# Attention and a mixture of experts on one core: the expert stage in groups of 32 slots, four experts to a tile, two tiles to a step

## The chip, the cores and the metric

The kernel runs on one core of a Trainium2 chip, in one launch. The metric is the device time of that core in microseconds (us); lower is better. Engines are named as in the profile: PE (TensorE), DVE (VectorE), ACT (ScalarE), POOL (GpSimd) and SP (SyncE, which here only issues DMAs).

## The reference

```python
# x, ctx: (8, 128, 256) fp32; 32 query heads in 8 groups of keys and values
x = x + xattn(layernorm(x), ctx, ctx, Wq, Wk, Wv, Wfc, bfc)
# then, on the layernorm of x (n = 1024 tokens of 256):
logits = flat @ Wr.T + 0.5 * (task_dist @ affinity.T)          # 64 experts
_, topk_idx = top_k(logits + router_bias, 4)
topk_scores = softmax(logits) at topk_idx, divided by their sum + 1e-8
g = einsum('nd,edf->enf', flat, Wg); u = einsum('nd,edf->enf', flat, Wu)   # 256 -> 64 per expert
hw = silu(g) * u * combine.T
out = einsum('enf,efd->nd', hw, Wd)                              # 64 -> 256
out = out + two shared experts of width 256 on every token
x = x + out
```

All data is fp32. Each of the 1024 tokens goes to 4 of the 64 experts, so there are 4096 pairs of token and expert, spread unevenly, as the router draws them.

## The kernel before

The first 165 us hold attention, the shared experts and the router, and the change leaves them as they are but for sizes. What it rewrites is the **expert stage** behind them.

The 4096 pairs are laid into **slots**. Each expert owns one group of `GROUP` = 64 slots, and experts with more tokens get further groups, which are handed out at run time. A **tile** is 128 slots, so two groups: tile g of the first `STATIC` = 32 tiles holds experts 2g and 2g+1, and 32 `DYNAMIC` tiles hold the further groups. That is `GRPS` = 64 tiles. POOL scatters the normalised rows of the tokens into `x_slots` in HBM by 32 indirect DMAs (L525), one for each batch of 128 tokens and choice k. The tiles are then worked through, and POOL gathers the results from `y_slots` (L541, four indirect DMAs per batch) for DVE to add them up with their weights (`combine`, L1072).

For one tile g the work is this chain, every link of which is one function on one engine:

- SP loads 128 rows into `xt` (L404); PE turns them in two 128x128 transposes (`turn_slots`, L1103); ACT copies them to `xTs` (`slots_turned`, L693).
- PE multiplies with gate and up weights (`slots_gate_up`, L1464): two chunks of the 256 inputs, each for the two experts, 64 slots stationary and 128 columns moving. The outputs of the two experts lie at partitions 0 to 63 and 64 to 127. ACT takes the silu (`slots_silu`, L698), DVE the product (`slots_hidden`, L1053), written twice side by side.
- PE turns the hidden rows (`turn_hidden`, again L1103), ACT copies them (`hidden_turned`, L703), PE multiplies with the down weights (`slots_down`, L1485), DVE copies the result (`slots_out`, L1061), and SP stores it to `y_slots` (L408).

The engines run this as a software pipeline written out by hand: in round t PE turns tile t, does gate and up of tile t-1, turns the hidden rows of tile t-2, and multiplies down tile t-3. Semaphores are the only order between engines; every engine is strictly in its program's order.

All 64 experts' weights lie in SBUF in `w_all`, a block of 384 columns each. Static tiles read them there. For a dynamic tile the expert is known only at run time, so its block is copied to a fixed place first, with a register holding the offset: the first group's by DVE (`first_weights`, L1066), the second's by POOL (`second_weights`, L533), into five places each, so up to five tiles ahead. Each of the two engines loads its 32 offsets by one register load (`TENSOR_LOAD`) from the tile `erow` ahead of its loop (L1082 and L546), while POOL still scatters. `COMBINE_AT` says after which rounds DVE adds up a batch.

An fp32 matmul stands in the trace as two records, a transpose as one. `bank` is PSUM, `after_wlo`, `after_whi` and `after_sil` are SBUF places reused in this stage.

Of the kernel before, what the change touches and what calls it, by code (L numbers as in the profile page):

```python
# [18 lines left out]
P = 128  # L19
# [52 lines left out]

COMBINE_AT = tuple(t for t in (STATIC + 4 * (b + 1) + 9 for b in range(B)) if t < GRPS + 3)

# [6 lines left out]
def build(nc, x, ctx, Wq, Wk, Wv, Wfc, bfc, Wr, rbias, aff, W1, b1, W2, b2, Wg, Wu, Wd, Sg, Su, Sd,  # L81
# [3 lines left out]
    with ExitStack() as stack:  # L85
# [36 lines left out]
        def carve(name, begin):  # L122
# [14 lines left out]
        of_w = carve("before_w", w_at + 4 * FIRST_EXPERTS * BLOCK)  # L137
        wqT = sb("wqT", [P, NC * D])
# [48 lines left out]
        x2n = sb("x2n", [P, D])  # L187
        x2hi = sb("x2hi", [P, NC, TOK], F32R)
# [11 lines left out]
        x_tiles = 4  # L200
        xt_all = sb("xt_all", [P, x_tiles * D])
        xt = [xt_all[:, i * D:(i + 1) * D] for i in range(x_tiles)]
# [16 lines left out]
        sm = of_raw(B * E)  # L219
        lg = sb("lg", [P, B, E])  # L220
# [20 lines left out]
        erow = sb("erow", [1, 2 * DYNAMIC], I32)  # L241
# [8 lines left out]

        of_hi = carve("after_whi", whi_at)
        of_lo = carve("after_wlo", wlo_at)
# [3 lines left out]
        of_sil = carve("after_sil", sil_at)  # L256
        w_copy = [[of_sil(BLOCK) for i in range(5)] for q in range(2)]
        ysb = [of_lo(D) for i in range(3)]
        xTs = [of_lo(D) for i in range(2)]
        sil2 = [of_lo(F) for i in range(2)]  # L260
        h2 = [of_lo(P) for i in range(2)]
        hTs = [of_lo(P) for i in range(2)]
# [9 lines left out]
        xt_in = [sem(f"xt_in{i}") for i in range(4)]  # L272
# [22 lines left out]
        g_const, g_xb, g_ln, g_clear, g_wlo, g_x2, g_zero, g_copy = (  # L295
            sem(f"g_{n}") for n in ("const", "xb", "ln", "clear", "wlo", "x2", "zero", "copy"))
# [30 lines left out]
        def wait(eng, s, value):  # L327

            if isinstance(value, int) and value <= 0:
                return  # L330
            eng.wait_ge(s, value)

# [4 lines left out]
        def _(sp):  # L337
# [63 lines left out]
            def load_slots(g):  # L401
                i = g % x_tiles
                wait(sp, pe_x, g - x_tiles + 1)
                sp.dma_start(xt[i][:], x_slots[g * P:(g + 1) * P, :]).then_inc(xt_in[i], 16)  # L404

            def store_slots(g):
                sp.wait_ge(v_y, g + 1)
                sp.dma_start(y_slots[g * P:(g + 1) * P, :], ysb[g % 3]).then_inc(y_stored[g % 3], 16)  # L408
# [6 lines left out]
            for t in range(-3, GRPS + 3):  # L415
                if 0 <= t + 3 < GRPS:
                    load_slots(t + 3)
                if 0 <= t - 3:
                    store_slots(t - 3)
                if t in COMBINE_AT:  # L420
                    store_out(COMBINE_AT.index(t))
            for b in range(len(COMBINE_AT), B):
                store_out(b)
# [4 lines left out]
        def _(pool):  # L428
# [99 lines left out]
            def second_weights(g):  # L528
                if g == STATIC:
                    pool.wait_ge(pe_D, SHARED_STEPS)  # L530
                    pool.wait_ge(v_su, SHARED_STEPS)
                wait(pool, pe_y, g - 4 if g >= STATIC + 5 else 0)
                nc.gpsimd.tensor_copy(w_copy[1][g % 5], w_all[:, bass.ds(at[g - STATIC], BLOCK)]).then_inc(g_copy, 1)  # L533

            def gather(b):
                last = STATIC + (DYNAMIC // B) * (b + 1)
                for i in range(3):
                    pool.wait_ge(y_stored[i], 16 * ((last - i + 2) // 3))
# [6 lines left out]
            pool.wait_ge(v_gate, gate_step("offsets in a row"))  # L545
# [4 lines left out]
            for g in range(STATIC, GRPS + 10):  # L550
                if g < GRPS:
                    second_weights(g)
# [6 lines left out]
        def _(act):  # L559
# [145 lines left out]
            for t in range(GRPS + 2):  # L705
                if t < GRPS:
                    slots_turned(t)
# [811 lines left out]
```

## Time and profile before

| what | us |
|---|---|
| median of 3 runs (353.23 to 359.46) | 355.12 |
| the profiled execution | 355.22 |
| its span, first to last instruction | 353.3 |
| PE busy (77%) | 271.4 |
| DVE busy (59%) | 209.2 |
| ACT busy (45%) | 157.8 |
| POOL busy (33%) | 118.2 |
| last scatter starts | 208.9 |
| first matmul of the expert stage | 213.4 |
| last matmul of the expert stage ends | 338.2 |

The span is what lies between the first and the last instruction; the time is 1.9 us more. Busy shares are means over stages of very different kinds, so the rows below are taken by stretch.

### The profile page before, as it was taken

Reading aid. Unit: us, or ns where it says so; the run is one execution under the profiler, and the core shown is the slowest. Engines: PE = TensorE matmul, PEld = TensorE weight load, DVE = VectorE, ACT = ScalarE, POOL = GpSimd, SP = SyncE. Lnnn points to the kernel's source line nnn. Section 1 sums busy time; section 2 is a strip of 40 time slices with the busy share of each in tenths; the row PEclk is TensorE's granted clock in tenths of the full one; section 3 lists DMA queues with packets and bytes.
Section 4 is the critical chain, followed back from the end, with each engine's and each line's share of the span. In section 5 each row is a group of like instructions: output and inputs, shape, how many; then the busy total and the mean of one; then the engine's idle time right before and its main releaser. Section 6 shows DMA issues by size and latency. Waiting matters only on the chain.

```text
span 353.3 us, 6809 instructions
## 1 busy us (share of the span) xinstructions
PE 271.4 (77%) x2129; PEld 187.2 (53%) x2129; DVE 209.2 (59%) x568; ACT 157.8 (45%) x428; POOL 118.2 (33%) x219
## 2 busy tenths in 40 slices
PE   3689999999998999985080008999999988698710
PEld 2456667676755688874070005666666655355400
DVE  4477888787884343659959001444445758568552
ACT  2447977786776436110060004555555544234300
POOL 5346231222022210000777780000000376667552
PEclk9999999999999999899565555999999999769855
DMA  6802043673387769993122223455555467657542
GB/s 198 252 15 76 2 142 120 216 239 115 125 179 176 174 153 226 239 218 68 74 104 104 105 90 107 148 152 164 162 154 164 152 200 211 185 159 192 163 124 84
DMA packets 62572, 52.40 MB, mean 148 GB/s; under 512 B 4612, under 2 KB 60488, under 8 KB 62536
## 3 DMA queue, kind: packets, MB, share of 16 engines
q1 hardware_dynamic: 59464, 43.57, 44.7%
q0 software_dynamic: 3072, 8.39, 7.7%
q8 instruction: 18, 0.29, 0.4%
q14 instruction: 18, 0.15, 0.1%
HBM read 29.92 MB, written 22.02 MB: 147 GB/s over the span
## 4 chain that ended last, share of the span: by engine, by line
PE 58%; POOL 10%; DMA 9%; DVE 9%; issue 7%; POOLq 2%; ACT 2%; SPq 2%; ACTq 0%; DVEq 0%
PE bank L1103 14%; PE bank L1464 9%; POOL x_slots L525 7%; PE bank L1147 6%; PE bank L1485 6%; DMA xt_all<-x_slots 5%; PE bank L1222 5%; PE bank L1202 4%; PE bank L1212 4%; PE bank L1107 3%; POOL after_whi L541 2%; DMA before_wlo<-in_L_xattn_Wfc 2%; PE bank L1338 2%; POOLq L546 2%; DVE xb_all L1072 2%
## 5 line engine op out<-in xcount | busy, mean ns | idle before, releaser
L1053 DVE TENSOR_TENSOR after_wlo<-bank,after_wlo 128x128 f32<-128x128 f32 x64 | 18.6, 291 | 66.9 <-ACT after_wlo L698 66.9
L1103 PE MATMUL bank<-ident,xt_all 128*128 128x128 f32 x128 | 33.6, 346 | 30.0 <-DMA xt_all<-x_slots 29.9
L693 ACT ACTIVATE after_wlo<-bank 128x256 f32<-128x256 f32 x64 | 24.6, 384 | 65.3 <-PE bank L1103 65.1
L744 DVE TENSOR_REDUCE mx<-bank 128x4 f32<-128x512 f32 x64 | 41.8, 685 | 11.6 <-PE bank L1202 10.7
L604 ACT ACTIVATE before_w<-bank 128x512 f32<-128x512 f32 x64 | 38.2, 617 | 15.0 <-PE bank L1212 14.9
L525 POOL DMA_INDIRECT x_slots<-x_all,idx x28 | 28.2, 1007 | 47.1 <-DVE wqT L955 38.9
L1103 PEld LDWEIGHTS bank<-ident,xt_all 128*128 128x128 f32 x128 | 20.2, 207 | 41.9 <-DMA xt_all<-x_slots 31.8
L533 POOL COPY after_sil<-w_all 128x384 f32 x32 | 15.9, 519 | 73.0 <-PE bank L1485 72.9
L541 POOL DMA_INDIRECT after_whi<-y_slots,idx x32 | 31.5, 984 | 17.2 <-DMA y_slots<-after_wlo 9.5
L1061 DVE COPY after_wlo<-bank 128x256 f32<-128x256 f32 x64 | 27.1, 424 | 9.2 <-PE bank L1485 3.6
L1202 PE MATMUL bank<-before_w,before_w 128*128 128x512 f32 x64 | 27.9, 460 | 2.7 <-ACT before_w L598 1.4
L1212 PE MATMUL bank<-before_w,before_w 128*128 128x512 f32 x64 | 27.5, 435 | 1.3 <-ACT before_w L604 1.0
L1464 PE MATMUL bank<-after_sil,after_wlo 128*64 128x128 f32 x256 | 23.2, 307 | 5.7 <-POOL after_sil L533 5.7
L698 ACT ACTIVATE after_wlo<-bank 128x64 f32<-128x64 f32 x64 | 14.3, 223 | 23.1 <-PE bank L1464 23.1
L1147 PE MATMUL bank<-x2hi,whi_all 128*128 128x512 f32 x32 | 14.0, 436 | 13.3 <-DVE hh L766 13.3
L1103 PE MATMUL bank<-ident,after_wlo 128*128 128x128 f32 x64 | 22.2, 346 | 0.8 <-DVE after_wlo L1053 0.8
L1464 PE MATMUL bank<-w_all,after_wlo 128*64 128x128 f32 x256 | 22.4, 299 | 0.0
L581 ACT ACTIVATE hhi<-hh 128x512 fp32r<-128x512 f32 x8 | 5.0, 630 | 36.9 <-DVEq L768 36.9
L442 POOL TENSOR_TENSOR terms<-stats 128x2 f32<-128x2 f32 (+1 forms) x10 | 2.0, 200 | 56.0 <-DVE stats L722 56.0
L1072 DVE SCALAR_TENSOR_TENSOR xb_all<-after_whi,wk,xb_all 128x256 f32<-128x256 f32 x32 | 15.5, 485 | 8.3 <-DMA after_whi<-y_slots,idx 7.5
L1464 PEld LDWEIGHTS bank<-after_sil,after_wlo 128*64 128x64 f32 x256 | 14.9, 147 | 10.4 <-issue 4.6
L703 ACT ACTIVATE after_wlo<-bank 128x128 f32<-128x128 f32 x64 | 17.7, 277 | 4.6 <-PE bank L1103 2.9
(198 smaller groups left out, 591.9 us busy)
## 6 DMA issues: line engine op xcount, KB each, us to landing
x_slots<-before_sil SPq DMA_DIRECT2D x8, 1024.0 KB, 6.0
xt_all<-x_slots SPq DMA_DIRECT2D x64, 128.0 KB, 2.3
y_slots<-after_wlo SPq DMA_DIRECT2D x64, 128.0 KB, 1.9
w_all<-in_L_ffn_Wg SPq DMA_DIRECT2D x8, 512.0 KB, 5.5
w_all<-in_L_ffn_Wu SPq DMA_DIRECT2D x8, 512.0 KB, 7.1
w_all<-in_L_ffn_Wd SPq DMA_DIRECT2D x16, 256.0 KB, 6.9
out<-xb_all SPq DMA_DIRECT2D x8, 128.0 KB, 2.4
x_all<-in_x SPq DMA_DIRECT2D x1, 896.0 KB, 5.2
```

The source lines that it names most:

```text
L525: nc.gpsimd.indirect_dma_start(out=x_slots[:], out_offset=bass.IndirectOffsetOnAxis(ap=idx[:, b * TOPK + k:b * TOPK + k + 1], axis=0), in_ ...
L541: nc.gpsimd.indirect_dma_start(out=got[b % 3][:, k * D:(k + 1) * D], out_offset=None, in_=y_slots[0:last * P], in_offset=bass.IndirectOffs ...
L604: nc.scalar.activation(Pr[g], ST_ps[g % 2][:], exp, scale=SCALE).then_inc(a_exp, 1)
L693: nc.scalar.activation(xTs[g % 2], XT_ps[g % 2][:, 0:D], copy).then_inc(a_xs, 1)
L744: nc.vector.tensor_reduce(mx[par][:, J * g:J * g + J], S_ps[g % 2][:].rearrange("p (j t) -> p j t", j=J), AX_X, ALU.max).then_inc(v_max, 1)
L1061: nc.vector.tensor_copy(ysb[g % 3].rearrange("p (h d) -> p h d", h=NC), Y_ps[:].rearrange("p (h d) -> p h d", h=NC)[:, :, 0:P]).then_inc(v ...
L1072: ins = nc.vector.scalar_tensor_tensor(out=rows, in0=got[b % 3][:, k * D:(k + 1) * D], scalar=wk[:, b * TOPK + k:b * TOPK + k + 1], in1=ro ...
L1103: return nc.tensor.transpose(out_, in_, ident[0:k, 0:k])
L1147: ins = mm(out_, w(c), r(c), start=(first and i == 0), stop=(last_ and i == n_ - 1))
L1202: mm(S_ps[i % 2][:], qT[o][:, i * T:(i + 1) * T], kT[o][:, G * SG * T:(G + 1) * SG * T], start=True, stop=True).then_inc(pe_S, 1)
L1212: mm(ST_ps[g % 2][:], kT[odd][:, g * T:(g + 1) * T], qT[odd][:, G * J * T:(G + 1) * J * T], start=True, stop=True).then_inc(pe_ST, 1)
L1464: last = mm(GU_ps[g % 2][q * GROUP:(q + 1) * GROUP, 0:P].rearrange("p (m f) -> p m f", m=2), xTs[g % 2][:, c * P + q * GROUP:c * P + (q + ...
```

## The change

`GROUP` goes from 64 to 32 slots. Four groups (`PER`) lie side by side in a tile of 128 slots, so the 64 experts' own groups fill 16 static tiles in place of 32; there are 32 dynamic tiles as before, now with 128 groups (`NGROUPS`) in place of 64. That makes 48 tiles (`GRPS`), worked in 24 steps of two tiles (`TS`): 8 static, 16 dynamic. The zeroed and scattered `x_slots` is 6144 rows in place of 8192.

Every instruction of ACT and DVE and every transfer of SP now covers two tiles; PE's gate-up and down products run for four groups of 32 slots each. The pipeline has two stages in place of four: in step t, PE does gate and up of step t, the down product of t-1, turns the slots of t+2 and turns the hidden rows of t. A dynamic step needs 8 blocks copied (`PIECES`), into four sets (`SETS`). DVE copies 2 of them, ACT 3, POOL 3 in the first eight dynamic steps (`LATE` = 8); from then on DVE 3, ACT 4, POOL 1. ACT loads its offsets inside its loop: three register loads after the silu of step 1, four more after the silu of step 14. The bounds assertions on the offsets are dropped.

```diff
-GROUP = 64
-STATIC = E // 2
+GROUP = 32
+PER = P // GROUP
+STATIC = E // PER
 DYNAMIC = 32
 GRPS = STATIC + DYNAMIC
+NGROUPS = DYNAMIC * PER
 SLOTS = GRPS * P
+TS = 2
+STEPS, FIRST_STEP = GRPS // TS, STATIC // TS
+DSTEPS = STEPS - FIRST_STEP
+SETS = 4
+PIECES = TS * PER
...
-COMBINE_AT = tuple(t for t in (STATIC + 4 * (b + 1) + 9 for b in range(B)) if t < GRPS + 3)
+BY_VECTOR, BY_SCALAR, BY_POOL = (0, 1), (2, 3, 4), (5,)
+LATE = DSTEPS // 2
+LATE_SCALAR, LATE_VECTOR = 6, 7
+def last_step(b):
+    return FIRST_STEP + TS * (b + 1) - 1
+def vector_pieces(d):
+    return BY_VECTOR + ((LATE_VECTOR,) if d >= LATE else ())
+def scalar_pieces(d):
+    return BY_SCALAR + ((LATE_SCALAR,) if d >= LATE else ())
+def pool_pieces(d):
+    return BY_POOL + ((LATE_SCALAR, LATE_VECTOR) if d < LATE else ())
+COMBINE_AT = {last_step(b) + 5: b for b in range(B)}
...
+        def offsets_of(engine, j, lo, hi):
+            return nc.values_load_multi_w_load_instructions(
+                erow[0:1, j * DSTEPS + lo:j * DSTEPS + hi], engines=[engine], min_val=0, max_val=(E - 1) * BLOCK,
...
+            def load_slots(k):
+                wait(sp, pe_x, k - 1)
+                sp.dma_start(xt[k % 2].rearrange("p (a d) -> p a d", a=TS), rows_of(x_slots, k)).then_inc(xt_in[k % 2], 16)
+            for t in range(STEPS + 4):
+                if t < STEPS:
+                    load_slots(t)
+                if 0 <= t - 4:
+                    store_slots(t - 4)
+                if t - 5 in COMBINE_AT:
+                    store_out(COMBINE_AT[t - 5])
...
+            def pool_weights(d):
+                wait(pool, pe_y, FIRST_STEP + d - SETS + 1 if d >= SETS else 0)
+                for j in pool_pieces(d):
...
+            gathers = {last_step(b) + 4: b for b in range(B)}
+            for t in range(FIRST_STEP, last_step(B - 1) + 5):
+                if t < STEPS:
+                    pool_weights(t - FIRST_STEP)
+                if t in gathers:
+                    gather(gathers[t])
...
+            slots_turned(0)
+            slots_turned(1)
+            for t in range(STEPS):
+                slots_silu(t)
+                if t == 1:
+                    act.wait_ge(v_gate, gate_step("weights of the slots"))
+                    act.wait_ge(pe_D, SHARED_STEPS)
+                    load_offsets(0, LATE)
+                    for k in range(E // 8):
+                        act.wait_ge(w_in[k], 64)
+                d = t + 2 - FIRST_STEP
+                if d == LATE:
+                    load_offsets(LATE, DSTEPS)
+                mine = scalar_pieces(d) if 0 <= d < DSTEPS else ()
+                for j in mine[:2]:
+                    scalar_weights(d, j)
+                if t + 2 < STEPS:
+                    slots_turned(t + 2)
+                for j in mine[2:]:
+                    scalar_weights(d, j)
+                hidden_turned(t)
...
+            for t in range(STEPS + 1):
+                if t < STEPS:
+                    slots_hidden(t)
+                if 0 <= t - 1:
+                    slots_out(t - 1)
+                if 0 <= t + 2 - FIRST_STEP < DSTEPS:
+                    vector_weights(t + 2 - FIRST_STEP)
+                if t in COMBINE_AT:
+                    combine(COMBINE_AT[t])
...
+                for a in range(TS):
+                    for c in range(NC):
+                        for q in range(PER):
+                            slots = (c * TS + a) * P + q * GROUP
+                            last = mm(GU_ps[k % 2][group(q), a * P:(a + 1) * P].rearrange("p (m f) -> p m f", m=2),
+                                      xTs[k % 2][:, slots:slots + GROUP],
...
+                for a in range(TS):
+                    for h in range(NC):
+                        for q in range(PER):
+                            f = slice(h * F, (h + 1) * F)
+                            last = mm(Y_ps[group(q), h * 512 + a * P:h * 512 + (a + 1) * P],
+                                      hTs[k % 2][f, a * P + q * GROUP:a * P + (q + 1) * GROUP],
...
+            turn_slots(0)
+            turn_slots(1)
+            for t in range(STEPS + 1):
+                if t < STEPS:
+                    slots_gate_up(t)
+                if 0 <= t - 1:
+                    slots_down(t - 1)
+                if t + 2 < STEPS:
+                    turn_slots(t + 2)
+                if t < STEPS:
+                    turn_hidden(t)
```

On PE, one round of a static tile before: gate and up, the hidden rows turned, down, and the next slots turned.

```order
L1464 MATMUL bank<-w_all,after_wlo_93 64x128 [waits v_h2,a_xs]
L1464 MATMUL bank<-w_all,after_wlo_93 64x128 x3
L1103 MATMUL bank<-ident,after_wlo_98 128x128 [waits a_hT,v_h2]
L1485 MATMUL bank<-w_all,after_wlo_99 64x128 [waits v_y,a_hT]
L1485 MATMUL bank<-w_all,after_wlo_99 64x128 x3
L1103 MATMUL bank<-ident,xt_all 128x128 [waits a_xs,xt_in0]
L1103 MATMUL bank<-ident,xt_all 128x128
```

And one step of two static tiles now, in the same stretch (L1560 is gate and up, L1584 down, L1194 the transposes):

```order
L1560 MATMUL bank<-w_all,after_wlo_85 32x128 [waits w_in2,v_h2,a_xs]
L1560 MATMUL bank<-w_all,after_wlo_85 32x128 x15
L1584 MATMUL bank<-w_all,after_wlo_90 32x128 [waits v_y,a_hT]
L1584 MATMUL bank<-w_all,after_wlo_90 32x128 x15
L1194 MATMUL bank<-ident,xt_all 128x128 [waits a_xs,xt_in0]
L1194 MATMUL bank<-ident,xt_all 128x128 x3
L1194 MATMUL bank<-ident,after_wlo_87 128x128 [waits a_hT,v_h2]
L1194 MATMUL bank<-ident,after_wlo_87 128x128
```

Eleven instructions for a tile have become 38 for two: 16 gate-up, 16 down, six transposes, each kind now in one run.

On ACT, around a dynamic tile before (L693 slots, L698 silu, L703 hidden rows):

```order
L703 ACTIVATE after_wlo_100<-bank 128x128 [waits pe_y,pe_hT]
L693 ACTIVATE after_wlo_93<-bank 128x256 [waits pe_gu,pe_x]
L698 ACTIVATE after_wlo_96<-bank 128x64 [waits v_h2,pe_gu]
L703 ACTIVATE after_wlo_99<-bank 128x128 [waits pe_y,pe_hT]
L693 ACTIVATE after_wlo_94<-bank 128x256 [waits pe_gu,pe_x]
```

And now, at step 14, where the second set of offsets is loaded (L756 silu, L774 a weight copy and its register instruction, L751 slots, L763 hidden rows):

```order
L763 ACTIVATE after_wlo_90<-bank 128x256 [waits pe_y,pe_hT]
L756 ACTIVATE after_x_190496_91<-bank 128x128 [waits v_h2,pe_gu]
L384 TENSOR_LOAD erow x4
L774 ISA [waits pe_y]
L774 ACTIVATE after_sil_93<-w_all 128x384
L774 ISA
L774 ACTIVATE after_sil_94<-w_all 128x384
L751 ACTIVATE after_wlo_85<-bank 128x512 [waits pe_gu,pe_x]
```

The register loads and the copies stand between the silu and the copies that PE waits for.

## Rows read from the trace of the kernel before

**Rows 1.** Stretches: us; busy PE, PEld, DVE, ACT, POOL (records); PE clock, DMA share, GB/s.

```profile
213.40:220.40 7.00, 6.90 (x43) 4.15 (x43) 0.88 (x3) 3.93 (x10) 0.00 (x0) 0.52 0.33 98
220.40:267.40 47.00, 47.00 (x540) 30.53 (x536) 20.40 (x57) 24.74 (x84) 0.00 (x0) 1.00 0.51 155
267.40:305.50 38.10, 34.03 (x385) 21.87 (x386) 25.49 (x70) 18.07 (x61) 19.69 (x28) 1.00 0.62 182
305.50:315.70 10.20, 8.97 (x65) 4.96 (x62) 5.21 (x13) 2.65 (x9) 6.09 (x9) 0.50 0.52 157
...
338.20:353.30 15.10, 0.00 (x0) 0.00 (x0) 5.26 (x12) 0.00 (x0) 4.96 (x6) 0.50 0.32 97
```

**Rows 2.** Chain of waits, one static tile (start, us, what).

```profile
222.53 0.59 PE bank L1464 x8
223.11 0.26 PE bank L1103
223.38 0.38 PE bank L1485 x8
223.75 0.44 PE bank L1103 x2
```

**Rows 3.** Chain of waits in attention: matmuls of 32 output rows at four positions.

```profile
85.55 1.00 PE bank L1222 x8
```

**Rows 4.** Records running in two short pieces after a wait of PE.

```profile
302.92:302.97 0.05, 0.02 (x3) 0.05 (x3) 0.05 (x1) 0.05 (x1) 0.05 (x1) 1.00 0.87 164
302.97:303.03 0.06, 0.06 (x4) 0.06 (x8) 0.06 (x2) 0.06 (x1) 0.06 (x1) 1.00 1.96 341
```

**Rows 5.** Groups of instructions with their shapes: busy us, mean ns, idle before.

```profile
L693 ACT ACTIVATE after_wlo<-bank 128x256 f32<-128x256 f32 x64 | 24.6, 384 | 65.3 <-PE bank L1103 65.1
L703 ACT ACTIVATE after_wlo<-bank 128x128 f32<-128x128 f32 x64 | 17.7, 277 | 4.6 <-PE bank L1103 2.9
L604 ACT ACTIVATE before_w<-bank 128x512 f32<-128x512 f32 x64 | 38.2, 617 | 15.0 <-PE bank L1212 14.9
L581 ACT ACTIVATE hhi<-hh 128x512 fp32r<-128x512 f32 x8 | 5.0, 630 | 36.9 <-DVEq L768 36.9
L1061 DVE COPY after_wlo<-bank 128x256 f32<-128x256 f32 x64 | 27.1, 424 | 9.2 <-PE bank L1485 3.6
L1018 DVE TENSOR_TENSOR xb_all<-bank,xb_all 128x512 f32<-128x512 f32 x4 | 2.6, 684 | 0.0
L1066 DVE COPY after_sil<-w_all 128x384 f32 x32 | 15.5, 484 | 0.0
L1072 DVE SCALAR_TENSOR_TENSOR xb_all<-after_whi,wk,xb_all 128x256 f32<-128x256 f32 x32 | 15.5, 485 | 8.3 <-DMA after_whi<-y_slots,idx 7.5
L541 POOL DMA_INDIRECT after_whi<-y_slots,idx x32 | 31.5, 984 | 17.2 <-DMA y_slots<-after_wlo 9.5 <-issue 6.4 <-PE bank L1485 1.2
L533 POOL COPY after_sil<-w_all 128x384 f32 x32 | 15.9, 519 | 73.0 <-PE bank L1485 72.9
```

**Rows 6.** DVE's register load, its copies' register instructions and spread (ns, start us).

```profile
L1082 DVEq TENSOR_LOAD <-erow x1: 2753/2753/2753, 194.7 to 194.7; - x1
L1066 DVEq FUSED_REGOPS  x32: 46/46/52, 267.1 to 330.1; - x32
L1066 DVE COPY after_sil<-w_all x32: 350/425/1273, 267.4 to 330.8; 128x384 f32 x32
```

**Rows 7.** Chain of waits in the dynamic tiles: a late load and two cold products.

```profile
302.68 5.84 DMA xt_all<-x_slots
...
309.26 1.05 PE bank L1464 x8
310.73 0.64 PE bank L1485 x8
```

**Rows 8.** DMA issues over the span (KB each, median us to landing).

```profile
xt_all<-x_slots SPq DMA_DIRECT2D x64, 128.0 KB, 2.3
```

**Rows 9.** Timeline, one of POOL's gathers in the tail (start, us, what, idle before).

```profile
343.90 0.94 POOL L541 DMA_INDIRECT after_whi<-y_slots,idx  x1 [0.30 <-issue]
```

More of the change, by code:

```diff
@@ L71, with copies @@
 LN_STEPS = 7
-COMBINE_AT = tuple(t for t in (STATIC + 4 * (b + 1) + 9 for b in range(B)) if t < GRPS + 3)
+BY_VECTOR, BY_SCALAR, BY_POOL = (0, 1), (2, 3, 4), (5,)
[9 more added lines that the diff above has]
+    return BY_POOL + ((LATE_SCALAR, LATE_VECTOR) if d < LATE else ())
+def copies(pieces, d):
+    return sum(len(pieces(i)) for i in range(d + 1))
+COMBINE_AT = {last_step(b) + 5: b for b in range(B)}
 def gate_step(name):
@@ L543, in gather @@
                         in_offset=bass.IndirectOffsetOnAxis(ap=idx[:, b * TOPK + k:b * TOPK + k + 1], axis=0)).then_inc(got_in[b % 3], 16)
-            pool.wait_ge(v_gate, gate_step("offsets in a row"))
-            at = nc.values_load_multi_w_load_instructions(
-                erow[0:1, DYNAMIC:2 * DYNAMIC], engines=[mybir.EngineType.Pool], min_val=0, max_val=(E - 1) * BLOCK)[1]
+            pool.wait_ge(v_gate, gate_step("weights of the slots"))
+            pool.wait_ge(pe_D, SHARED_STEPS)
+            at_pool, at_six, at_seven = (offsets_of(mybir.EngineType.Pool, j, 0, n_)
+                                         for j, n_ in ((BY_POOL[0], DSTEPS), (LATE_SCALAR, LATE), (LATE_VECTOR, LATE)))
             for k in range(E // 8):
                 pool.wait_ge(w_in[k], 64)
-            for g in range(STATIC, GRPS + 10):
-                if g < GRPS:
-                    second_weights(g)
-                b = (g - STATIC - 6) // 4 - 1
-                if (g - STATIC - 6) % 4 == 0 and 0 <= b:
-                    gather(b)
+            gathers = {last_step(b) + 4: b for b in range(B)}
[4 more added lines that the diff above has]
+                    gather(gathers[t])
         @block.scalar
@@ new lines, in hidden_turned, with load_offsets, scalar_weights @@
+            def hidden_turned(k):
+                act.wait_ge(pe_hT, k + 1)
+                wait(act, pe_y, k - 1)
+                nc.scalar.activation(hTs[k % 2], HT_ps[k % 2][:, 0:TS * P], copy).then_inc(a_hT, 1)
+            at = {}
+            def load_offsets(lo, hi):
+                for j in scalar_pieces(lo):
+                    at[j] = dict(zip(range(lo, hi), offsets_of(mybir.EngineType.Activation, j, lo, hi)))
+            def scalar_weights(d, j):
+                if j == scalar_pieces(d)[0]:
+                    wait(act, pe_y, FIRST_STEP + d - SETS + 1 if d >= SETS else 0)
+                nc.scalar.activation(copy_of(d, j), w_all[:, bass.ds(at[j][d], BLOCK)], copy).then_inc(a_copy, 1)
@@ L993, in groups_to_experts @@
                 dve.wait_ge(pe_map, 1)
-                step("offsets in a row", nc.vector.tensor_copy(erow[:], M_ps[0:1, 0:2 * DYNAMIC]))
+                step("offsets in a row", nc.vector.tensor_copy(erow[:], M_ps[0:1, 0:NGROUPS]))
             def weights():
@@ new lines, in slots_down @@
+            def slots_down(k):
+                pe.wait_ge(a_hT, k + 1)
+                wait(pe, v_y, k)
+                if k == 0:
+                    pe.wait_ge(v_z, 4)
+                for a in range(TS):
+                    for h in range(NC):
[3 more added lines that the diff above has]
+                                      hTs[k % 2][f, a * P + q * GROUP:a * P + (q + 1) * GROUP],
+                                      weights_of(k, a, q)[f, 2 * NC * F:], start=(a == 0), stop=(a == TS - 1), skip_group_check=True)
+                last.then_inc(pe_y, 1)
```

245 lines of the change are left out of this document (107 added, 138 removed).

## The prediction

> **What bounds the kernel now.** I read the busy time by stretch first, to see which part of the stage is full of what; then the chain of waits, for the parts of one tile; then the groups with their shapes, for what each engine would pay for a larger piece. [rows 1]: from 220.4 to 267.4 us, in the static tiles, PE is busy in every one of the 47.00 us, at the full clock (1.00, 2.4 GHz), while ACT has 24.74 and DVE 20.40. A tile is 0.59 + 0.26 + 0.38 + 0.43 = 1.66 us of PE [rows 2]. From 267.4 to the last matmul at 338.2 us the 32 dynamic tiles take 70.8 us, 2.21 us each: PE still has most of it (34.03 of 38.10), and the rest is scattered: late loads of slots [rows 7], copies of weights, and 10.20 us at the half clock of 1.2 GHz behind such stalls [rows 1]. The tail of 15.1 us holds no PE at all [rows 1]. So the stage is PE's in the first half, and PE's with stalls in the second. What lies ahead of 213.4 us (POOL's 32 scatters set its end) does the same work before and after: the 2 MB of zeros that drop out are not on the chain. I count nothing for it.
>
> **PE, per step.** Gate-up puts 8 records at two column positions, so four in a row, in 0.59 us; down puts 8 at four positions, two in a row, in 0.38 us [rows 2]. So a record in a row costs (0.59 - 0.38) / 2 = 0.105 us, and a run of them 0.17 us once. Transposes: 0.43 us for two, 0.26 for one, so 0.17 each and 0.09 once. A step of two tiles now has 32 gate-up records at four positions (eight in a row): 0.17 + 0.84 = 1.01. 32 down records at eight positions (four in a row): 0.17 + 0.42 = 0.59. Four transposes 0.77, two 0.43. Sum **2.80 us a step**, against 3.32 for two tiles before; and there are 24 steps where there were 32 pairs of tiles.
>
> That four positions do run side by side is in attention: 8 records of 512 columns at four positions took 1.00 us [rows 3], and 0.17 + 2 x 4 x 0.105 = 1.01. Eight positions stand nowhere in the trace. If they ran four at a time, down would be 1.01 and the step 3.22; below, if a run's fixed cost were hidden behind the last one, 2.5. I take 2.80, the value that [rows 3] supports for four.
>
> **Whether PE is fed fast enough** is the large unknown, since a step has 70 matmul records and as many weight loads. Over a whole tile the trace never shows more than 19 in 1.66 us, one in 87 ns [rows 2]; 70 in 2.80 us is one in 40. In short it is faster: right behind a wait, within 0.11 us (302.92 to 303.03), 8 weight loads and 4 matmuls are running [rows 4]. I take that as the sign that a record costs PE's sequencer some 10 ns each, and nothing on the path.
>
> The Trainium skill (TensorE: Matmul & The Clock Gate, section "Wait — 56ns, not 53.3ns?") says that with decoding in microcode the sequencer spends about 62 ns on each matmul. By that rule, an estimate, 70 would take 4.34 us and the forecast would be some 15 us higher, since the later steps are long anyway. The 12 records within 0.11 us speak against it here.
>
> **ACT, per step.** Slots 128x512 0.617 (by L604), silu 128x128 0.277 (by L703), hidden rows 128x256 0.384 (by L693): 1.28 us [rows 5]. An SBUF copy of 384 columns has no row on ACT; 256 columns took 384 ns and 512 took 630 [rows 5], so 0.50, and 0.05 for its register instruction (DVE's, [rows 6]). With three copies 1.28 + 1.65 = **2.93 us**, with four **3.48 us**.
>
> **DVE, per step.** Product of 256 columns 0.42, results of 512 columns 0.68, a weight copy 0.484 + 0.046, half of a combine 2 x 0.485 = 0.97 [rows 5, 6]. With two copies and no combine 2.16 us; with three and a combine in every second step 0.42 + 0.68 + 1.59 + 0.97 = **3.66 us**. The copies spread from 350 to 1273 ns [rows 6], so two engines copying at once do cost something.
>
> **POOL, per step.** A gather is 4 x (0.94 + 0.30) [rows 9], so 2.5 a step, and a copy 0.52 [rows 5]: 3.06 with one copy. With three copies and gathers (steps 13 to 15) 4.2, but the four sets let POOL stand up to three steps ahead.
>
> **DMA.** Load, store, gather and output are some 0.85 MB in a late step, 218 GB/s at 3.9 us; the trace shows 182 at a share of 0.62 [rows 1]. It fits. A load has about two steps (5.6 us) less its own turn; the median is 2.3 us [rows 8], the worst 5.84 [rows 7]. So late loads mostly go, and I count none.
>
> **The register loads on ACT** are the added wait. DVE's single load of 32 offsets took 2.75 us [rows 6], hidden behind the scatter. ACT's are not hidden: behind the silu of step 1 stand three loads of 8, behind that of step 14 four of 8, and queued behind them are the slots' copy and the hidden rows, for which PE waits. Priced by the value (2.75 / 32 = 0.086), 24 and 32 values cost 2.1 and 2.8 us; by the load, 8.3 and 11.0. I take 3.0 and 4.0, near the first, as the one row is of a load of 32 values. The assertions between the offsets drop out.
>
> The Trainium skill (Runtime: NRT & Kernel Launch, section "Instruction fetch mechanics") gives such a load as about 200 ns a register even in bulk. By it, an estimate, the two would be 4.8 and 6.4 us, 4 us more in the sum. The trace's 86 ns per value is less than half of that.
>
> **The sum.** First matmul at 213.4; the first load is twice as large (0.3), and two cold turns of two tiles and a copy come ahead of step 0: 216.5. Steps 0 to 5, PE alone: 6 x 2.80 = 16.8. Steps 6 to 13, ACT 2.93 against PE 2.80, with 0.2 for each waiting on the other: 8 x 3.1 = 24.8. Steps 14 to 21, DVE 3.66, ACT 3.48, POOL 3.06: 8 x 3.9 = 31.2, again 0.2 of coupling. Steps 22, 23 and the last down: 2 x 2.80 and 1.4 = 7.0. Register loads 7.0. Clock: cold, gate-up takes 1.05 for 0.59 and down 0.64 for 0.38 [rows 2, 7], so a step 4.9, 2.1 more; I count one and a half steps at the start (3.0), and two after the stall of step 14, where 4.9 stands against 3.9 (2.0). Together 216.5 + 16.8 + 24.8 + 31.2 + 7.0 + 7.0 + 3.0 + 2.0 = 308.3. The tail is the same work: 15.1, and 0.3 for the larger store: 323.7. With the 1.9 outside the span: 325.6, say **326 us**. The profiled execution (355.22) is at the median (355.12), so no shift. That is 8% less. Within 2% is about what a measurement of this kernel can tell from no change, so "same" is 348 to 362.
>
> **Rivals.**
>
> *PE is bound by its records.* If a matmul record with its weight load never comes faster than the 87 ns of [rows 2], a step is 70 x 0.087 = 6.1 us, 24 steps 146 us, and with 216.5, 1.4, 3 for the start, 15.4 and 1.9 the time is 384 us: **slower**, by 8%. It decides from (362 - 238) / (24 x 70) = 74 ns on. For it: 87 ns is the best that a whole tile shows, though there the array accounts for all of it. Against it: [rows 4]. Between 46 and 74 ns it would give 316 to 362. 7% for the slow end, 5% for what lies between, 2 of them within 2%.
>
> *The dynamic steps don't get better than before.* Copies double from 64 to 128, DVE, POOL and ACT all come near 3.5 us, and what one loses the others wait for. A pair of dynamic tiles took 70.8 / 16 = 4.42 us before. 16 x 4.42 = 70.7 in place of 56.0: 341 us. For it: the spread of the copies [rows 6], and POOL's 4.2 in steps 13 to 15. Against it: the loads get more room, and no single engine's sum reaches it. 20%.
>
> *The register loads cost by the load*: 19.3 in place of 7.0, and the clock stays low longer after each (2): 340 us. 12%.
>
> *All overlaps well*: coupling none (-3.2), registers by the value (-2.1), no clock lost behind step 14 (-2), eight positions cheap and fixed costs hidden in the first steps (-2): 316 us. 15%.
>
> *Four groups don't run side by side* (the change would not do what it says): gate-up and down each at two positions, 16 in a row: 1.85 each, a step 4.9: 24 steps 118 us, 356 us. [rows 3] speaks against it. 1%.
>
> **How the numbers follow.** The forecast has 40%, slow dynamic steps 20%, good overlap 15%, register loads by the load 12%, records 12%, positions 1%. Of these, slow steps and dear register loads would have to come together (15 + 14, 355 us) to leave "faster"; I give that 4 of their 32. With 2 of the records and the 1 of the positions that is 0.07 for the same, 0.07 slower, 0.86 faster. The range leaves out that 14% above and the lower half of the overlap case, 7%: 313 to 345.
>
> **What would show it.** The last matmul near 308 us. In steps 2 to 5, PE without gaps and 2.8 us from one gate-up run to the next; 32 gate-up records in about 1.0 us. If records bind: PE's matmul starts evenly spaced, with no engine to wait for. ACT's two blocks of register loads, 3 and 4 us, with PE idle behind each and the clock at 0.50 after the second. DVE and ACT busy for over 85% in steps 14 to 21. The forecast is wrong if any of three sizes is: the spacing of records, the register loads, or the coupling of the late steps.

## The result, and the profile after

The changed kernel took **310.58 us** (median of 10 runs, 307.85 to 313.45), the kernel before, on the same chip, 354.93 us (10 runs): ratio **0.877**, interval 0.8726 to 0.8813. It is faster, as forecast; but 326 was 15 us too high, and the range (from 313) missed it. The profiled execution took 311.7 us, with a span of 309.9. Some executions of a kernel run at a lower granted clock and take longer; the ratios, and the times of the experiments below, are of the others.

The stage by stretches, cut at the starts of gate-up runs (columns as in [rows 1]): start with step 0, steps 1 to 3, 4 and 5, 6 to 13, 14 and 15, 16 to 21, 22 to the last down, tail.

```profile
214.60:221.20 6.60, 4.60 (x48) 3.57 (x48) 0.42 (x1) 3.22 (x5) 2.60 (x6) 0.66 0.48 154
221.20:229.60 8.40, 7.56 (x211) 5.80 (x210) 3.16 (x6) 3.05 (x10) 0.00 (x0) 1.00 0.51 155
229.60:234.75 5.15, 5.08 (x141) 3.87 (x140) 2.05 (x4) 2.31 (x7) 0.00 (x0) 1.00 0.70 214
234.75:257.28 22.53, 20.68 (x561) 15.54 (x561) 14.67 (x31) 19.28 (x49) 8.48 (x14) 1.00 0.67 206
257.28:266.19 8.91, 6.11 (x141) 4.56 (x141) 7.13 (x16) 4.50 (x13) 7.36 (x11) 0.85 0.63 199
266.19:288.09 21.90, 17.82 (x421) 13.09 (x420) 17.79 (x40) 16.93 (x44) 14.12 (x17) 0.91 0.76 224
288.09:294.60 6.51, 4.91 (x165) 3.23 (x164) 4.88 (x12) 2.37 (x7) 4.69 (x5) 1.00 0.59 173
294.60:309.90 15.30, 0.00 (x0) 0.00 (x0) 6.56 (x13) 0.00 (x0) 7.21 (x8) 0.60 0.46 144
```

Against [rows 1]: 24 steps where there were 64 tiles; they run from 218.0 to 294.6 us. While the weights are static, PE is full (5.08 of 5.15). The last matmul ends at 294.6 instead of 338.2, and the tail (15.3) is as long as before. So the whole gain lies ahead of the last matmul. In steps 6 to 13 ACT is nearly as full (19.28 of 22.53) as PE (20.68). In steps 16 to 21 nobody is: PE 81%, DVE 81%, ACT 77%.

One static step in PE's timeline (start, us, instruction, shapes, number of records):

```profile
229.61 1.08 PE L1560 MATMUL bank<-w_all,after_wlo 128*32 128x128 f32 x32
230.62 0.67 PE L1584 MATMUL bank<-w_all,after_wlo 64*32 64x128 f32 x32
231.22 0.74 PE L1194 MATMUL bank<-ident,xt_all 128*128 128x128 f32 x4
231.80 0.38 PE L1194 MATMUL bank<-ident,after_wlo 128*128 128x128 f32 x2
232.11 1.08 PE L1560 MATMUL bank<-w_all,after_wlo 128*32 128x128 f32 x32
```

From one gate-up run to the next is **2.50 us**. By starts it is 1.01 for gate-up, 0.60 for down, 0.89 for the six transposes. A tile of [rows 2] took 1.66, two of them 3.32. Down's 32 records start 0.60 / 32 = 19 ns apart on average. The 32 of gate-up, at four positions, take 1.01: eight positions do run side by side.

The largest single loss of the dynamic half, by the chain of waits from step 14 on (start, us, what; `ACTq` is the sequencer of ACT, L384 a register load):

```profile
258.42 0.28 ACT after_x L756
258.70 0.55 ACTq L384
...
259.28 0.54 ACTq L384
...
259.85 0.55 ACTq L384
...
260.43 0.54 ACTq L384
...
261.94 0.58 ACT after_wlo L751
262.51 0.82 ACT after_sil L774 x2
263.34 0.28 ACT after_wlo L763
...
263.66 1.11 PE bank L1584 x32
```

All seven of ACT's register loads (ns: least, median, most; first and last start):

```profile
L384 ACTq TENSOR_LOAD <-erow x7: 543/547/824, 222.4 to 260.4; - x7
```

The same stall in the timeline of ACT and PE (in brackets the idle time before, and what ended it):

```profile
261.09 0.94 ACT L774 ACTIVATE after_sil<-w_all 128x384 f32 x2 [2.40 <-issue]
263.66 0.85 PE L1584 MATMUL bank<-after_x,after_wlo 64*32 64x128 f32 x18 [2.80 <-ACT after_wlo L763]
```

ACT stands 2.40 us over the four loads, then makes the queued weight copies, the slots' copy and the hidden rows, and PE stands 2.80: step 15 takes 6.4 us. The clock fell to 0.5 behind it, at 263.4, for 3.4 us, and again at 273.7. Before, it was low for 10.2 us in the dynamic half [rows 1].

### The profile page after: what moved, and what is told of

It is laid out like the page before. It is cut to its first block, busy times and chain, and to the rows that moved or that the text cites. A ratio compares the mean times of both kernels' runs of the same rounds, so it can differ in the third digit from the quotient of the medians.

```text
span 309.9 us, 7098 instructions
## 1 busy us (share of the span) xinstructions
PE 225.6 (73%) x2593; PEld 166.3 (54%) x2593; DVE 194.0 (63%) x496; ACT 151.8 (49%) x364; POOL 118.1 (38%) x219
## 4 chain that ended last, share of the span: by engine, by line
PE 50%; POOL 15%; DVE 9%; issue 9%; DMA 7%; ACT 5%; SPq 1%; POOLq 1%; ACTq 1%; DVEq 0%
POOL x_slots L583 10%; PE bank L1194 8%; PE bank L1238 7%; PE bank L1303 6%; PE bank L1293 5%; PE bank L1313 5%; POOL after_whi L598 4%; PE bank L1198 4%; PE bank L1560 3%; PE bank L1584 3%; DMA before_wlo<-in_L_xattn_Wfc 3%; PE bank L1429 2%; DMA xt_all<-x_slots 2%; PE bank L1447 2%; DVE mx L829 1%
## 5 line engine op out<-in xcount | busy, mean ns | idle before, releaser
L829 DVE TENSOR_REDUCE mx<-bank 128x4 f32<-128x512 f32 x64 | 41.9, 685 | 13.4 <-PE bank L1293 12.4
L1194 PE MATMUL bank<-ident,xt_all 128*128 128x128 f32 x96 | 19.0, 327 | 29.3 <-DMA xt_all<-x_slots 29.1
L1138 DVE TENSOR_TENSOR after_wlo<-bank,after_x 128x256 f32<-128x256 f32 x24 | 10.1, 423 | 43.1 <-ACT after_x L756 43.1
L751 ACT ACTIVATE after_wlo<-bank 128x512 f32<-128x512 f32 x24 | 14.3, 597 | 43.8 <-PE bank L1194 41.6
L1194 PEld LDWEIGHTS bank<-ident,xt_all 128*128 128x128 f32 x96 | 14.1, 210 | 34.8 <-DMA xt_all<-x_slots 31.1
L1303 PEld LDWEIGHTS bank<-before_w,before_w 128*128 128x128 f32 x64 | 12.2, 193 | 13.4 <-issue 6.1
L1198 PEld LDWEIGHTS bank<-ident_r,before_w 128*128 128x128 f32 x144 | 14.7, 148 | 8.5 <-issue 5.0
L1198 PE MATMUL bank<-ident_r,before_w 128*128 128x128 f32 x144 | 17.4, 270 | 1.7 <-DVE before_w L947 1.1
L1313 PE MATMUL bank<-before_w,before_w 128*32 128x512 f32 x128 | 17.0, 604 | 0.2 <-ACT before_w L662 0.2
L518 POOL TENSOR_TENSOR wlo_all<-raw_all,whi_all 128x768 fp32r<-128x768 f32 x4 | 7.2, 1819 | 21.8 <-ACT whi_all L627 21.8
L1293 PEld LDWEIGHTS bank<-before_w,before_w 128*128 128x128 f32 x64 | 12.3, 203 | 4.9 <-DVE mx L829 2.0
L1238 PEld LDWEIGHTS bank<-x2hi,whi_all 128*128 128x128 f32 x32 | 6.4, 199 | 15.6 <-DVE hh L851 13.8
L1194 PE MATMUL bank<-ident,before_w 128*128 128x128 f32 x80 | 14.0, 293 | 0.8 <-DVE before_w L824 0.3
```

The lines of the kernel that those rows point to most:

```text
L751: nc.scalar.activation(xTs[k % 2], XT_ps[k % 2][:], copy).then_inc(a_xs, 1)
L829: nc.vector.tensor_reduce(mx[par][:, J * g:J * g + J], S_ps[g % 2][:].rearrange("p (j t) -> p j t", j=J), AX_X, ALU.max).then_inc(v_max, 1)
L1194: return nc.tensor.transpose(out_, in_, ident[0:k, 0:k])
L1198: return nc.tensor.transpose(out_.bitcast(F32R), in_, ident_r[:])
L1238: ins = mm(out_, w(c), r(c), start=(first and i == 0), stop=(last_ and i == n_ - 1))
L1293: mm(S_ps[i % 2][:], qT[o][:, i * T:(i + 1) * T], kT[o][:, G * SG * T:(G + 1) * SG * T], start=True, stop=True).then_inc(pe_S, 1)
```

## The experiments

Each is compared with the kernel before, run beside it on the same chip.

**1. Which half of the change gives the gain.** Pairs alone, with groups of 64 (32 steps). Here and in the next kernel three engines make the weight copies, as in the changed kernel:

```
- GROUP = 32
+ GROUP = 64          # PER 4 -> 2; pieces DVE 0 (3 late), ACT 1, POOL 2 (3 early)
```

> The changed kernel with groups of 64 slots again (two experts to a tile, 32 static and 32 dynamic tiles), but still two tiles a step and copies by three engines (a step has 4 blocks: DVE 1, ACT 1, POOL 2, later DVE 2, ACT 1, POOL 1). Theory A (both halves of the change pay): PE's step is as short as with groups of 32 (2.5 us, since as many records stand in a row at a position), there are 8 static steps more (+20 us), and the 16 dynamic steps, with half the copies, lose some 0.5 us each (-8): 320 to 330 us. Theory B (smaller groups are all of it, pairs bring nothing): 350 to 356. Theory C (pairs are all of it): 308 to 314.

326.18 us, ratio 0.9175 (0.9115 to 0.9234). And groups of 32 alone, one tile a step in the kernel before's four stages:

```
- TS = 2
+ TS = 1              # SETS 8, four xt buffers, PE's loop in four stages
```

> Groups of 32, four to a tile, 48 tiles, but one tile a step in the pipeline of four stages of the kernel before (the same order on PE, four slot buffers); copies by three engines (DVE 1, ACT 2, POOL 1 a tile), ACT's offsets in two portions. Theory A (a run on PE costs its fixed part whatever it holds, and gate-up has as many records in a row as before): a static tile is 1.66 us as before, 16 of them instead of 32 save 27 us, and the dynamic tiles, with twice the copies, take 2.2 to 2.4 us each, 0 to 6 more: 328 to 335. Theory B (the pairs bring little, groups nearly all): 312 to 320.

326.93 us, ratio 0.9281 (0.9171 to 0.9392), a little less than expected. Its static tile, by its chain of waits:

```profile
231.98 0.43 PE bank L1189 x2
232.42 0.57 PE bank L1555 x16
232.99 0.26 PE bank L1189
233.25 0.38 PE bank L1579 x16
```

Sixteen records at four positions take 0.57 us, no more than the 0.59 of eight at two in [rows 2]. And the six transposes of two steps in one run, in the kernel with pairs alone, take 0.89 us where they stand here as 2 x (0.43 + 0.26) = 1.38:

```profile
225.15 0.89 PE bank L1194 x6
226.04 1.05 PE bank L1560 x16
```

In PE's time the halves multiply: 64 tiles x 1.66 = 106 us before; 48 x 1.64 = 79 with groups alone (-27; measured, by the mean of each side, -25); 32 steps x 2.50 = 80 with pairs alone (-26; -29); 24 x 2.50 = 60 with both (-46; -44). The intervals of the ratios are 4 us to each side for groups alone and 2 for pairs alone. So about half of the gain is fewer tiles (groups of 32 leave less of a tile empty, and four positions cost nothing), and half is fewer, longer runs.

**2. The early register loads, taken off the path.** The first three ACT loads go ahead of the loop, behind POOL's scatters:

```
+ act.wait_ge(v_gate, ...); act.wait_ge(pe_D, SHARED_STEPS); load_offsets(0, LATE)
  for t in ...:
-     (the same two waits and the loads behind the silu of step 1)
```

> The changed kernel, but ACT loads its first 24 offsets ahead of the loop, while POOL still scatters, and not behind the silu of step 1. The three loads take 1.9 us there in the trace. Theory A (what stands on ACT between silu and the slots' copy is on the path): 1 to 2 us less, 308.5 to 309.5. Theory B (step 1 is cold and waiting anyway): no change.

311.12 us, 0.8771 (0.8717 to 0.8826): no difference that can be measured from the changed kernel, nor from its repeat on the same chip (311.20, in 3). In the trace the step that was 3.4 us became 2.6, but step 4 took 2.9: its gate-up run lasted 1.39 us in place of 1.01, with no engine and no transfer to wait for, and why is open. So 0.9 us is the most that these loads had cost.

**3. The loads doubled.** A first version repeated the call and threw its result away:

```
  load_offsets(0, LATE)
+ load_offsets(0, LATE)
```

> The changed kernel with each of ACT's register loads made twice: 24 values more behind the silu of step 1, 32 more behind that of step 14. Theory A (a value costs 75 to 80 ns and all of it is on the path): 1.9 + 2.5 = 4.4 us more, 315, and up to 2 more where PE's clock falls longer. Theory B (the pipeline has slack for it): under 1.5 us more.

311.2 us, 0.8778 (0.8724 to 0.8831), but its trace has 3 and 4 loads, no more: the unused ones had been dropped in building. It says nothing of the price; it is a repeat of the changed kernel. In a later version the even steps use one set and the odd ones the other, so that both stay, run beside the unchanged one:

```
- at[j] = dict(zip(range(lo, hi), offsets_of(Activation, j, lo, hi)))
+ first, second = offsets_of(...), offsets_of(...)
+ at[j] = {d: (first if d % 2 else second)[d - lo] for d in range(lo, hi)}
```

> The changed kernel with each of ACT's register loads made twice and both used (odd steps take their offset from the first, even ones from the second): six loads at step 1, eight at step 14. Theory A (they are on the path in full): 1.9 + 2.5 = 4.4 us more than the changed kernel, and up to 2 for PE's clock. Theory B (the late steps make good what the stalls lose, since POOL's gathers set the end): 0 to 1.5 us more.

> The changed kernel once more, as it is, for the comparisons of this chip: 310.6 us, a ratio of 0.877.

315.7 us (0.8938, 0.8816 to 0.9059) against 310.5 (0.8796, 0.8696 to 0.8897): **+5.3 us** for 7 more loads of 8 values. The intervals overlap, since both hold the noise of the kernel before; the runs themselves don't (313.1 to 317.1 against 308.4 to 312.7). Its loads, and then ACT in the timeline behind the second block:

```profile
L384 ACTq TENSOR_LOAD <-erow x14: 538/546/1002, 220.7 to 266.0; - x14
```

```profile
266.65 0.94 ACT L776 ACTIVATE after_sil<-w_all 128x384 f32 x2 [5.25 <-issue]
```

The added loads themselves are some 4.5 us; the step behind the first block went from 3.4 to 6.1, the one behind the second from 6.4 to 9.2 (steps 13 to 15 together from 12.4 to 14.7). Behind the first block the clock also fell for 3.4 us, and the step after it took 3.4 for 2.5. So the added loads are on the path nearly whole.

**4. The late loads, one at a time.** The first three ahead of the loop as in 2, and the four of the second half one each in steps 10 to 13:

```
+ if LATE - 4 <= d < LATE:
+     j = scalar_pieces(LATE)[d - LATE + 4]
+     late[j] = ...offsets_of(Activation, j, LATE, DSTEPS)
```

> The changed kernel with ACT's first three register loads ahead of its loop and the other four one by one behind the silus of steps 10 to 13, in place of four in a row at step 14 (2.5 us there, step 15 to 16 takes 6.4 us). Theory A (the stall at step 14 is on the path): 2 to 3 us less, 307.5 to 309. Theory B (POOL's gathers are behind by then and set the end, so PE's stall is made good): no change, 310 to 312.

> The kernel with the spread register loads once more. Theory A (the four loads at step 14 are on the path, 2.5 us): 2 to 3 us less than the changed kernel. Theory B (the difference seen before was the chip's): equal to it within 1 us.

307.88 us (0.8657, 0.861 to 0.8703), and again, beside the changed kernel, 308.66 (0.8758, 0.8693 to 0.8824) against 310.5. That is 2.7 us on different chips and 1.8 on one, a little under the 2.80 that PE stood in the changed kernel. The intervals of the second pair overlap, and so do its runs; the interval of the first lies below the changed kernel's (from 0.8726). **No kernel that does the whole work is faster**, and one of experiment 7 is as fast. Step 15 went from 6.4 us (5.1 in the repeat) to 3.6. Step 13 now is the longest with 5.0, and behind it PE waits for a copy of POOL (us in total, times, longest):

```profile
PE bank L1563 <- POOL after_weights L590: 2.2, 1, 2.2
```

The changed kernel has this wait too, 0.7 us in the trace above (step 13 3.5 us) and 2.4 in that of its repeat (5.2): POOL makes three copies for step 14 behind four gathers, and the first gather had waited for a store. A last variation, on this version with the combine one step later, moved the border so that the second loads carry 11 values:

```
- LATE = DSTEPS // 2
+ LATE = 5
```

> As the kernel with the later combine, but POOL gives up two of its three copies from the fifth dynamic step on and not from the eighth, when its gathers begin; ACT has four and DVE three from there. Theory A (POOL, 4.2 us a step in steps 13 to 15, is what stretches steps 13 and 14): 1 to 3 us less. Theory B (POOL works far enough ahead, and ACT's fourth copy costs as much): no change or 1 us more.

314.26 us, 0.887 (0.8822 to 0.8918): worse. Register loads of ACT and DVE, and ACT in the timeline behind one of its own:

```profile
L384 ACTq TENSOR_LOAD <-erow x7: 545/2382/2882, 194.5 to 247.6; - x7
L384 DVEq TENSOR_LOAD <-erow x3: 1114/1351/2820, 194.7 to 197.3; - x3
```

```profile
238.20 0.94 ACT L774 ACTIVATE after_sil<-w_all 128x384 f32 x2 [2.73 <-issue]
```

Three of 5 values stay under 0.8 us, four of 11 took 2.38 to 2.88 each, where 8 took 0.55 and, in the kernel of single tiles, 16 took 1.0 to 1.4. DVE's one load of 11 is as dear (2820 ns), beside two of 16. Two steps grew to 6.1 and 5.4 us. The price goes neither by the value nor by the load. Why 11 is dearer than 16 is open: these loads also start at the sixth value of their row, all others at the first or in its middle, and the two weren't taken apart. The version does show one thing. It takes two of POOL's three copies away for the steps from 13 on, and steps 13 and 14, 5.2 and 4.4 us in the kernel that it was built on, take 3.1 each.

**5. Two engines for the copies instead of three.**

```
- BY_VECTOR, BY_SCALAR, BY_POOL = (0, 1), (2, 3, 4), (5,)
+ BY_VECTOR, BY_POOL = (0, 1, 2, 3), (4, 5, 6, 7)
```

> The changed kernel with the copies on DVE and POOL alone, four each in every dynamic step; ACT copies none and loads no offsets; DVE and POOL load their second half of offsets at the middle. Theory A (the third engine is needed once a step takes 8 copies): POOL has 4 x 0.52 + 2.5 = 4.6 us a step as soon as it gathers, DVE 0.42 + 0.68 + 4 x 0.45 + 0.97 = 3.9, so steps of 4.6 in place of 3.8 for the last ten, and 2.5 for the loads: 318 to 326 us. Theory B (copies are hidden whoever makes them, ACT's register loads are what costs): 306 to 311.

ACT loads no registers either; DVE and POOL each load four rows of offsets ahead of the loop and four in its middle. 319.1 us (two runs, 317.0 and 321.2), 0.8994 (0.8904 to 0.9084): some 8 us of the gain are gone. Its POOL in the late steps (the trace is of a run of 324.4 us):

```profile
273.30 0.97 POOL L597 DMA_INDIRECT after_whi<-y_slots,idx  x1 [0.16 <-issue]
...
278.04 1.21 POOL L589 COPY after_x<-w_all 128x384 f32 x2
279.20 1.14 POOL L589 COPY after_weights<-w_all 128x384 f32 x2
280.30 2.23 POOL L589 COPY after_gate<-w_all 128x384 f32 x4
282.68 0.97 POOL L597 DMA_INDIRECT after_whi<-y_slots,idx  x1 [0.16 <-issue]
```

Eight copies (4.6 us) stand between two batches' gathers, which now start 9.4 us apart, the four gathers' own 4.7 included. That isn't all of the loss: the longest step, 15 with 7.8 us, stands behind DVE's own block of four register loads (2.8 us). So the third engine earns its place, but what it is worth apart from the place of the loads isn't shown.

**6. What the dynamic steps cost beyond PE.** No copies at all:

```
- return copy_of(k - FIRST_STEP, a * PER + q)
+ return w_all[:, e * BLOCK:(e + 1) * BLOCK]    # a static block; copies left out
```

> The changed kernel without any weight copy and without ACT's register loads: the dynamic steps read the blocks of static experts in place, so their output is not the reference's. It prices the copies in all. Theory A (the late steps are long because copies and gathers share DVE and POOL and the copies ACT): all steps near 2.6 us, so 24 steps 64 us in place of 76.6, and 298 to 303 us. Theory B (the late steps are long because of gathers, combines and DMA alone): 308 to 311.

305.23 us, 0.8569 (0.8507 to 0.8631), between what the two theories gave. Steps 4 to 12 are 2.5 us; late ones are still up to 4.4. What PE waits for there, DVE's product (which stands behind combines whose gathered rows aren't there) and loads of slots:

```profile
PE bank L1183 <- DVE after_wlo L1129: 3.9, 3, 2.6
PE bank L1183 <- DMA xt_all<-x_slots: 3.6, 6, 1.5
```

Copies, with their register loads, were worth 5 us by the times and 7 by the ratios. Without the gathers and combines of seven batches:

```
- for k in range(TOPK):
+ for k in range(TOPK if b == B - 1 else 0):
```

> The changed kernel with the gathers and the combine of the last batch alone; those of the other seven are left out (their rows of the output lack the routed experts). It prices gathers and combines together. Theory A (they are what stretches steps 14 to 23 from ACT's 3 us to 3.85): some 7 us less, 301 to 305. Theory B (ACT's four copies bind these steps): 308 to 311.

305.18 us, 0.8574 (0.8519 to 0.8629): the late steps settle at 3.13, the one behind the loads stays 6.1. So without copies the late steps wait for gathers and loads, and without gathers they go at a pace that the copies set: each of the two is close behind the other, and taking one away brings 5 to 7 us.

That pace is a loop of waits, seen in the changed kernel's chain in the middle steps, which take 2.72 us each (five in a row):

```profile
237.64 0.52 ACT after_sil L774
238.15 0.28 ACT after_wlo L763
...
238.48 0.67 PE bank L1584 x32
239.15 0.69 PE bank L1194 x4
...
240.36 0.52 ACT after_x L774
```

ACT's last copy lets the hidden rows go, PE's down product waits for them, four transposes follow, ACT takes the slots, and its next copy starts 0.50 us behind that: 237.64 to 240.36. PE's gate-up and ACT's other two copies run beside this chain. A fourth copy stands in it, and lengthens it by the 0.41 us between two copies: 2.72 + 0.41 = 3.13, what the late steps take here, and without copies it is PE's 2.50.

**7. The order of DVE's combine.** The longest piece that comes back in its queue is this block, in the changed kernel's timeline:

```profile
270.75 2.04 DVE L1161 SCALAR_TENSOR_TENSOR xb_all<-after_whi,wk,xb_all 128x256 f32<-128x256 f32 x4
272.71 0.42 DVE L1138 TENSOR_TENSOR after_wlo<-bank,after_x 128x256 f32<-128x256 f32 x1
```

Three versions: its four operations over two steps; the block one step later, on the version of 4; and both together.

```
- combine(COMBINE_AT[t])
+ combine(COMBINE_AT[t], (0, 1));  combine(COMBINE_AT[t - 1], (2, 3))
```

```
- COMBINE_AT = {last_step(b) + 5: b for b in range(B)}
+ COMBINE_AT = {last_step(b) + 6: b for b in range(B)}
```

> The changed kernel with each batch's combine in two halves, two of its four operations at the end of one DVE step and two at the end of the next; output stores one step later. In the trace a whole combine (2.05 us in a row) holds the product that PE waits for. Theory A (the blocks are what couples the late steps): 1 to 3 us less, 308 to 309.5. Theory B (DVE's total is the bound, in whatever portions): no change.

> The kernel with the spread register loads (307.9 us), and each batch's combine and its output one step later. Without copies, DVE still stood 10.9 us in all at combines whose gathered rows had not landed, with PE's next product queued behind. Theory A (the combine is placed ahead of its data, and that wait is on the path): 1 to 3 us less, 305 to 307. Theory B (DVE's and ACT's totals bind): no change, 307 to 309.

> As the kernel with the later combine, and the combine also in two halves over two steps. Theory A (once the data is there in time, the 2 us block is the next thing that holds PE): another 0.5 to 1.5 us less. Theory B: no difference to the unsplit one.

310.41 us (0.8728, 0.8673 to 0.8783); 308.51 (0.8693, 0.8647 to 0.8739); 307.96 (0.8679, 0.8642 to 0.8716): none gains over the version it was built on. The first ran on the chip of the first run of 4, and its 310.41 against 307.88 is once more what spreading the loads brings. In the last, seven late steps in a row are the even 3.13 us of the loop, with gathers and all, but steps 13, 14 and 22 are longer, and the whole is the same. The order of that block isn't what costs.

## Why the prediction missed

By its own terms, against the profiled execution: start 216.5, measured 218.0 (+1.5: POOL's last scatter began at 210.8 in place of 208.9; over the profiled kernels the start lay between 215.4 and 218.2); steps 0 to 5 with their loads and the cold start 22.8, measured 16.7 (-6.1); steps 6 to 13 24.8, measured 22.5 (-2.3); steps 14 to 21 with loads and clock 37.2, measured 30.8 (-6.4); rest of PE 7.0, measured 6.5 (-0.5); tail and outside 17.3, measured 17.1. Together -14. **That PE's shorter work sets the gain held; the step that failed is "The sum"**, in four of its terms, all too dear.

- **PE, 2.80 us a step; 2.50.** Gate-up (1.01) and down (0.59 against 0.60) were right, eight positions too. The transposes were wrong: the six were priced as 0.77 and 0.43, two runs with a fixed part each. They stand next to each other, so there is one run. By the prediction's own 0.17 each and 0.09 once that would be 1.11; it was 0.89, and four of them take 0.58 up to the next start, so the price of one was too high too. Together that is 0.3 a step, 1.8 in the first six.
- **The register loads, 7.0; 4.3 in duration, up to 3.7 on the path (0.9 behind the first block, 2.80 behind the second).** The rule by the value was right for these loads (four of 8 in 2.2 to 2.5 us, under 80 ns a value), the rule by the load (19.3) wrong, and I should have taken the rival's 4.9 for the sum. Moving them all off brought 1.8 and 2.7, doubling them cost 5.3. The Trainium skill (Runtime: NRT & Kernel Launch, section "Instruction fetch mechanics") has about 200 ns a register, for loads that it describes as coming from HBM; `erow` lies in SBUF. The 547 ns for 8 are 68 ns each, far less; the loads of 11 values, 220 to 260 ns each, are above it.
- **The clock, 5.0; nothing in step 0, at most 2.9 later.** It rose at 219.1, 1.1 us into step 0. That step took 3.2 for 2.5, but its chain goes through ACT, which loads a table ahead of the first silu (`218.74 1.28 ACT L756 ACT_TABLE_LOAD   x1` in ACT's timeline), as it did before. In eleven profiled kernels of pairs the clock rose 0.9 to 2.6 us into step 0, and it took 3.17 or 3.18 in each; in four others it rose 4.0 to 4.2 us in, and steps 0 and 1 took 0.5 to 0.7 more together. From step 15 on it was low twice for 3.4 us. PE's runs in these stretches (gate-up 1.31 and 1.78, down 1.11 and 1.34, six transposes 1.48) are 2.9 us longer than at 1.00; in a repeat of the same kernel it stayed at 1.00 up to 295.8, with the same time, so how much of the 2.9 is on the path is open.
- **The coupling, 0.2 in each of 16 steps, on ACT's 2.93 and DVE's 3.66.** Both sums added durations. But neighbouring instructions of one engine overlap. Two neighbours in ACT's timeline (of the kernel with doubled loads), then the copies of the changed kernel, by line:

```profile
258.37 0.51 ACT L776 ACTIVATE after_weights<-w_all 128x384 f32 x1
258.78 0.51 ACT L776 ACTIVATE after_gate<-w_all 128x384 f32 x1
```

```profile
L774 ACT ACTIVATE after_sil<-w_all x22: 507/515/532, 236.1 to 279.6; 128x384 f32 x22
L1155 DVE COPY after_x<-w_all x10: 352/354/692, 242.6 to 284.4; 128x384 f32 x10
L1155 DVE COPY after_weights<-w_all x10: 345/570/1868, 245.3 to 288.5; 128x384 f32 x10
```

ACT's copies last 0.51 us and start 0.41 apart. Six instructions of an early dynamic step less 0.1 each bring 2.93 to 2.3, and the step came out at 2.72, not 3.1. It isn't ACT's sum with something for coupling: it is the loop of experiment 6, half of it on ACT and half on PE. DVE's copies, with medians mostly of 0.35 to 0.39 and a mean of 0.445, I had at 0.48. The late steps don't reach 3.9: without the 2.8 us of the loads they average (30.8 - 2.8) / 8 = 3.5. That is 3.13 of the loop and 0.4 of other waits.

One term that I put at nothing was there: POOL was to stand up to three steps ahead, so that its 4.2 us in steps 13 to 15 would not show. It was not ahead, and PE waited 0.7 us for its copy in this trace, 2.2 to 2.5 in six others.

What held: ahead of 213 us nothing, tail 15.3, DMA 224 GB/s with room, PE idle behind ACT's second block. DVE and ACT are at 81% and 77% in steps 16 to 21, short of the 85 that I named. **The rivals.** Bound by records: no; 74 ns would have decided, 19 were seen in down and 1.01 / 32 = 32 in gate-up. The Trainium skill (TensorE: Matmul & The Clock Gate, section "Wait — 56ns, not 53.3ns?") has 62 ns a matmul when decoded in microcode; the trace shows a third of it in down, so that rule does not bind here. Positions not side by side: no. Dynamic steps no better: the 16 from 6 to 21 took 22.5 + 30.8 = 53.3 us, where this rival had 70.7. Loads by the load: no. The overlap case, at 316, came nearest and was still too careful: it was right on the registers, and on a cheaper PE step in the first six, but it left the 2.80 for the later steps and the dear copies as they were, and the clock did fall. I had given 15% to what was in truth on the high side.

**What stays open:** of the late steps' 3.5 us the loop has 3.13; for the other 0.4 a step, 3 us in all, I can't name one holder. POOL's copies for step 14 are a part, and taking them off POOL without dearer register loads wasn't tried. Removing copies or gathers takes 5 to 7 us each; reordering the combine nothing. ACT's loads are 1.8 to 2.7 us of the whole.

## What to carry to other kernels

Where the profile shows an engine full of short runs, price a merge by counting runs after it: here 2 x 1.64 us in eight runs became 2.50 in three, 0.16 for each run less, and twice the positions were free. Price an engine's queue by the distance between starts, not by durations, and follow the chain through one whole step: two engines that are each less than full can hold each other in a loop, as ACT and PE do here at 2.72 us. And a load of registers belongs ahead of a loop or alone in a step: in one block (here four loads, 2.5 us) it stops the engine and all who wait for it.

## What the runs showed of the hardware

- 32 matmul records of 32 output rows and their weight loads start 19 ns apart on average at eight positions, 32 ns at four.
- A register load's price is not proportional: 0.55 us for 8 values, 2.4 to 2.9 for 11, 1.0 to 1.4 for 16, all on ACT; 2.8 for 11 on DVE.
- A DVE copy of 128x384 took 345 to 1868 ns for the same shape; POOL's took 497 to 693. Which neighbour stretches it wasn't tried.
